# A two-layer recurrent block: transposed output tail, decays from diagonal blocks, half of the expert mixture on GpSimd, negated keys

**Profiler page.** How to read it: one execution, slowest core, us unless ns; L and a number is a source line. 1 busy time by engine, 2 the same in 40 slices (tenths; PEclk the granted TensorE clock), 3 DMA queues, 4 the chain that set the end, 5 groups by cost and what they waited for, 6 DMA issues and landing times.

```text
span 219.0 us, 4330 instructions; the slowest of 8 cores (216.2 to 219.0 us)
## 1 busy us (share of the span) xinstructions
PE 196.1 (90%) x1500; PEld 128.3 (59%) x1500; DVE 148.8 (68%) x429; ACT 125.9 (58%) x290; POOL 47.3 (22%) x53
## 2 busy tenths in 40 slices
PE   5999999976969999999998997799998999999862
PEld 2656555545747686775654665576585544474551
DVE  2594956676687387887875655546576379989963
ACT  3246305339946558557559949845477684963380
POOL 2037150003343000124424302341000000035100
PEclk9999859995899999999999999999999999999975
DMA  6942499610000000212410200000000000000001
GB/s 132 301 187 96 148 331 299 203 36 0 3 0 6 1 0 3 96 40 102 119 75 10 49 3 3 0 3 1 1 3 0 0 0 0 0 0 3 3 0 48
DMA packets 5157, 12.63 MB, mean 58 GB/s; under 512 B 880, under 2 KB 1424, under 8 KB 4880
## 3 DMA queue, kind: packets, MB, share of 16 engines
q1 hardware_dynamic: 5136, 12.36, 18.0%
HBM read 6.82 MB, written 0.26 MB: 32 GB/s over the span
## 4 chain that ended last, share of the span: by engine, by line
PE 59%; DVE 25%; issue 6%; DMA 3%; ACT 3%; POOL 1%; SPq 1%; DVEq 1%; ACTq 0%
DVE MS L1295 5%; PE bank L582 5%; PE quad L636 4%; PE bank L414 4%; PE bank L673 4%; PE bank L479 3%; PE bank L555 3%; DMA MS<-tables 3%; PE bank L494 3%; PE quad L658 3%; DVE heads L1585 3%; PE bank L436 3%; PE bank L437 3%; PE bank L512 2%; DVE nmax L1392 2%
## 5 line engine op out<-in xcount | busy, mean ns | idle before, releaser
L1635 POOL TENSOR_TENSOR QK<-QK,swapped 128x512 f32<-128x512 f32 x16 | 20.4, 1288 | 53.4 <-DMA swapped<-sines 53.4
L1000 ACT ACTIVATE MS<-MS,fnm 128x128 f32<-128x128 f32 x64 | 24.9, 390 | 9.4 <-DVE fnm L1303 8.6
L1661 POOL TENSOR_TENSOR MS<-MS,frs 128x512 f32<-128x512 f32 x16 | 16.7, 1041 | 53.7 <-DVE frs L1306 53.7
L1295 DVE CUSTOM_DVE_ANT_0 MS<-bank,W,qn 128x128 f32<-128x128 f32 x64 | 18.6, 348 | 9.3 <-PE bank L494 7.9
L1392 DVE TENSOR_REDUCE nmax<-quad 128x4 f32<-128x1024 f32 x16 | 18.8, 1219 | 3.2 <-PE quad L636 3.0
L962 ACT ACTIVATE squares<-bank 128x512 f32<-128x512 f32 x16 | 9.6, 598 | 17.5 <-DVE sines L1262 17.3
L1073 ACT ACTIVATE PT<-quad 128x1024 f32<-128x1024 f32 x16 | 15.5, 1017 | 4.4 <-PE quad L658 3.8
L494 PE MATMUL bank<-QK 64*64 64x64 f32 (+2 forms) x256 | 14.6, 285 | 3.2 <-DVEq L1302 3.2
L414 PE MATMUL bank<-W 128*128 128x256 f32 x48 | 15.8, 427 | 1.3 <-ACTq L965 0.8
L494 PEld LDWEIGHTS bank<-QK 64*64 64x64 f32 (+1 forms) x256 | 10.6, 156 | 8.0 <-issue 5.5
L512 PE MATMUL bank<-W,MS 128*128 128x128 f32 x64 | 11.0, 297 | 4.4 <-DVEq L1302 1.8
(11 more groups left out here) (217 smaller groups left out, 426.9 us busy)
## 6 DMA issues: line engine op xcount, KB each, us to landing
swapped<-sines SPq DMA_DIRECT2D x32, 128.0 KB, 2.1
W<-w SPq DMA_DIRECT2D x1, 1562.0 KB, 15.6
W<-w SPq DMA_DIRECT2D x1, 1561.5 KB, 9.6
V<-V SPq DMA_DIRECT2D x8, 128.0 KB, 2.4
W<-w SPq DMA_DIRECT2D x1, 793.5 KB, 4.8
W<-w SPq DMA_DIRECT2D x1, 594.5 KB, 9.7
W<-w SPq DMA_DIRECT2D x1, 544.0 KB, 8.7
W<-w SPq DMA_DIRECT2D x2, 256.0 KB, 6.6
```

The costliest lines, as they stand in the source:

```text
L1000: m = A(P, P, ACT.Exp, bias=pair_rows(fnm, b, s)[:, i:i + 1], accum_out=pair_rows(fsum, b, s)[:, i:i + 1])
L1295: dve.tensor_tensor_reduce(pair(MS, b, s)[:, c], t[:, a:a + 128], wt("band")[:, i % 2 * 128:i % 2 * 128 + 128], qn[:, 2 * b + i % 2, h:h + ...
L1635: gp.tensor_tensor(QK[:, p, :, tokens(b)], QK[:, p, :, tokens(b)], swapped[:, b, k % NSIN, :, :], ALU.add)\
L1661: gp.tensor_tensor(P, P, pair_rows(frs, b, s - 1).unsqueeze(2).to_broadcast([128, 4, 128]), ALU.mult)\
```

**Old kernel.**

| | before |
|---|---|
| median time | 220.76 us (lowest 219.8) |
| time of the profiled execution, and its span on the slowest core | 220.79 us, 219.0 us |
| spans of the 8 cores | 216.2 to 219.0 us |
| busy: TensorE, VectorE, ScalarE, GpSimd | 196.1 us (90%), 148.8 (68%), 125.9 (58%), 47.3 (22%) |
| chain that ended last, by engine | TensorE 59%, VectorE 25%, waiting for nothing shown 6%, DMA 3%, ScalarE 3% |
| DMA | 12.63 MB, mean 58 GB/s |

**Reference program.**

```python
xn = layernorm(x)
s = latent_attention(xn)                 # 16 heads of 8
g = silu(local_transformer(xn))          # depth 2, 8 heads of 64, window 64
x = x + s * g
# in local_transformer, for each head:   q, k = l2norm(q) * qs, l2norm(k) * ks, then rotary
sim = 8 * q @ k.T ; sim[outside the window] = -max ; attn = softmax(sim) ; o = attn @ v

xn = layernorm(x)
# state space, 4 heads of 64, 128 states
z, xBC, dt = split(xn @ in_proj.T) ; xs, B, C = split(silu(conv4(xBC)))
dt = softplus(dt + dt_bias) ; dA = exp(-exp(A_log) * dt)
S_t = dA_t * S_(t-1) + (dt_t * xs_t) outer B_t ; y_t = S_t @ C_t + D * xs_t
y = y * silu(z) ; y = y * rsqrt(mean(y * y) + 1e-5) * norm_w
s = xn + y @ out_proj.T
# mixture: the gates are one number per sequence and expert, two of eight are not zero
logits = mean_over_rows(xn) @ gate_w.T + gate_b ; gates = softmax(keep the top 2 of logits)
m = sum over e of gates[e] * gelu(xn @ expert_w[e].T + expert_b[e])
x = x + s * silu(m)
```

**Modification.**

- Tail: the output product is made transposed (channels on partitions). The mean of squares is made with the 128x128 matrix of means, so that it stands on all partitions, and Ln and Exp run on 128x256 for each sequence. VectorE multiplies product, norm and gate and adds the sum in three 128x256 operations; TensorE transposes the result, ScalarE copies it to rows, and the store follows. The transposes of gate and sum are gone.
- Decays: instead of four products with a broadcast column as weights, one product of a block of ones with 512 columns of diagonal blocks. VectorE makes the first set of diagonal blocks, GpSimd the other three.
- Mixture: VectorE adds up sequence 0, GpSimd sequence 1 (a multiplication and an addition for each expert, the first a multiplication alone).
- Weights of the scan are written over the decays.
- Keys are negated through the matrix that spreads their norms and the mask is positive, so that the row minimum is the negated maximum; the separate negation is gone, and each exponential waits for its own block.
- The order of the steps of layer 1 is changed.

```diff
 C_STEPS = [
-    ("c_dt", 0), ("c_expert", 0), ("c_expert", 1), ("c_dt", 1), ("c_conv", 0), ("c_conv", 1), ("c_conv_bc",),
-    ("c_decay", 0), ("c_expert", 2), ("c_decay", 1), ("c_z",), ("c_mix", 0), ("c_rows",), ("c_mix", 1),
-    ("c_weight", 0), ("c_weight", 1), ("c_mix", 2), ("c_weight", 2), ("c_weight", 3), ("c_decay", 2), ("c_decay", 3),
-    ("c_weight", 4), ("c_expert", 3), ("c_state", 0), ("c_state", 1), ("c_state", 2), ("c_state", 3), ("c_mix", 3),
-    ("c_expert", 4), ("c_y", 0), ("c_mix", 4), ("c_y", 1), ("c_expert", 5), ("c_state", 4), ("c_state", 5),
-    ("c_mix", 5), ("c_weight", 5), ("c_expert", 6), ("c_mix", 6), ("c_state", 6), ("c_state", 7), ("c_mix", 7),
-    ("c_squares", 0), ("c_expert", 7), ("c_out", 0), ("c_squares", 1), ("c_gate",), ("c_out", 1), ("c_weight", 6),
-    ("c_end", 0), ("c_end", 1), ("c_rstd",), ("c_weight", 7),
+    ("c_dt", 0), ("c_expert", 0), ("c_expert", 1), ("c_dt", 1), ("c_conv", 0), ("c_conv", 1), ("c_diag", 0),
+    ("c_diag", 1), ("c_conv_bc",), ("c_z",), ("c_diag", 2), ("c_diag", 3), ("c_mix", 0), ("c_decay", 0), ("c_mix", 1),
+    ("c_expert", 2), ("c_expert", 3), ("c_decay", 1), ("c_rows",), ("c_mix", 2), ("c_weight", 0), ("c_decay", 2),
+    ("c_expert", 4), ("c_mix", 3), ("c_weight", 1), ("c_weight", 2), ("c_weight", 3), ("c_decay", 3), ("c_y", 0),
+    ("c_weight", 4), ("c_state", 0), ("c_expert", 5), ("c_state", 1), ("c_state", 2), ("c_state", 3), ("c_expert", 6),
+    ("c_weight", 5), ("c_expert", 7), ("c_state", 4), ("c_state", 5), ("c_mix", 4), ("c_state", 6), ("c_state", 7),
+    ("c_squares", 0), ("c_weight", 6), ("c_weight", 7), ("c_y", 1), ("c_out", 0), ("c_mix", 5), ("c_mix", 6),
+    ("c_out", 1), ("c_rstd", 0), ("c_squares", 1), ("c_mix", 7), ("c_gate",), ("c_rstd", 1), ("c_end", 0),
+    ("c_end", 1),
 ]
...
-        wgt = [per_head(qk_flat[:, 0:FP * TOK]), per_head(V[:, :, :].rearrange("p t d -> p (t d)"))]
+        diag = qk_flat[:, 0:FP * TOK].rearrange("p (k h i t) -> p k h i t", k=NB * MH // 2, h=2, i=2)
...
             def c_decay(k):
 
                 if k == 0:
-                    pe.wait_ge(S["dA"], 1)
+                    pe.wait_ge(S["diag"], 1)
+                else:
+                    pe.wait_ge(S["diag_pool"], k)
                 pe.wait_ge(*bank_free(("m_dA", k)))
                 t, full = bank_to_fill(("m_dA", k))
-                for a in range(2):
-                    bb, h = (2 * k + a) // MH, (2 * k + a) % MH
-                    for i in range(2):
-                        m = mm(t[:, a * SEQ + i * 128:a * SEQ + i * 128 + 128],
-                               dt_dA[:, 2 * bb + i, h:h + 1].to_broadcast([128, 128]), ident, start=True, stop=True)
-                m.then_inc(full, 1)
+                mm(t[:, :], ONE.to_broadcast([128, 128]), diag[:, k, :, :, :].rearrange("p h i t -> p (h i t)"),
+                   start=True, stop=True).then_inc(full, 1)
...
-                mm(o, xd[:, 2 * bb, h, :], wgt[bb][:, h, 0:256], start=True, stop=False)
-                mm(o[:, 128:256], xd[:, 2 * bb + 1, h, :], wgt[bb][:, h, 256:384], start=False,
+                mm(o, xd[:, 2 * bb, h, :], dec[bb][:, h, 0:256], start=True, stop=False)
+                mm(o[:, 128:256], xd[:, 2 * bb + 1, h, :], dec[bb][:, h, 256:384], start=False,
...
-            def c_gate():
-
-                pe.wait_ge(S["c_silu"], 1)
-                pe.wait_ge(*bank_free("gateT"))
-                t, full = bank_to_fill("gateT")
-                for j in range(NT):
-                    m = pe.transpose(t[:, j * 128:j * 128 + 128], gate_c[:, j * 128:j * 128 + 128], ident)
+            def c_squares(bb):
+
+                pe.wait_ge(S["y_squared"], bb + 1)
+                pe.wait_ge(*bank_free(("m_ss", bb)))
+                t, full = bank_to_fill(("m_ss", bb))
+                for j in range(2):
+                    m = mm(t[:, 0:SEQ], wt("mean"), ysq[:, j, bb, :], start=(j == 0), stop=(j == 1))
                 m.then_inc(full, 1)
 
-            def c_squares(bb):
-
-                if bb == 0:
-                    return
-                pe.wait_ge(*bank_free("m_ss"))
-                t, full = bank_to_fill("m_ss")
-                for i in range(NT):
-                    pe.wait_ge(S["y_squared"], i // 2 + 1)
-                    for j in range(2):
-                        m = mm(t[:, i:i + 1], ysq[:, j, i // 2, i % 2 * 128:i % 2 * 128 + 128], wt("mean")[:, 0:1],
-                               start=(j == 0), stop=(j == 1))
+            def c_out(b):
+
+                pe.wait_ge(S["y_gated"], b + 1)
+                for j in range(2):
+                    m = mm(EXPB[b][:, 0:SEQ], outp[:, j, :], ym[:, j, b, :], start=(j == 0), stop=(j == 1))
+                m.then_inc(S["m_out"], 1)
+
+            def c_end(b):
+
+                pe.wait_ge(S["out_T"], 3 * (b + 1))
+                pe.wait_ge(*bank_free(("outT", b)))
+                t, full = bank_to_fill(("outT", b))
+                for j in range(2):
+                    m = pe.transpose(t[:, j * 128:j * 128 + 128], out_T[:, tokens(b)][:, j * 128:j * 128 + 128], ident)
                 m.then_inc(full, 1)
-
...
             def f_exps(l, b, s):
 
                 log_exp()
-                act.wait_ge(S["f_negmax", b], 5 * (l * FP + s + 1))
                 for i in range(4):
+                    act.wait_ge(S["f_negmax", b], 4 * (l * FP + s) + i + 1)
                     P = pair(MS, b, s)[:, i * 128:i * 128 + 128]
-                    m = A(P, P, ACT.Exp, bias=pair_rows(fnm, b, s)[:, i:i + 1],
+                    m = A(P, P, ACT.Exp, scale=-1.0, bias=pair_rows(fnm, b, s)[:, i:i + 1],
                           accum_out=pair_rows(fsum, b, s)[:, i:i + 1])
                 m.then_inc(S["f_exp", b], 1)
...
+            def c_diag(k):
+
+                if k == 0:
+                    log_exp()
+                    act.wait_ge(S["dt_a"], 1)
+                    A(dt_dA, dt_dA, ACT.Exp).then_inc(S["dA"], 1)
+
             def c_conv_bc():
 
-                log_exp()
-                act.wait_ge(S["dt_a"], 1)
-                A(dt_dA, dt_dA, ACT.Exp).then_inc(S["dA"], 1)
                 table_of(ACT.Silu)
...
                 table_of(ACT.Silu)
                 act.wait_ge(S["mixed"], NE)
+                act.wait_ge(S["mixed_pool"], NE)
                 A(gate_c, gate_c, ACT.Silu).then_inc(S["c_silu"], 1)
-                log_exp()
-                act.wait_ge(*bank_filled("gateT"))
-                t, free = bank_to_read("gateT")
-                A(gate_rows[:, :, :].rearrange("p t d -> p (t d)"), t[:, :], ACT.Identity).then_inc(S["gate_rows"], 1)
-                act.wait_ge(S["gate_rows"], 1)
-                act.sem_inc(free, 1)
...
-            def c_rstd():
+            def c_rstd(b):
 
                 log_exp()
-                act.wait_ge(*bank_filled("m_ss"))
-                t, free = bank_to_read("m_ss")
-                A(y_ms[:, :], t[:, 0:NT], ACT.Ln, bias=EPS, scale=0.5).then_inc(S["y_log"], 1)
-                act.wait_ge(S["y_log"], 1)
+                act.wait_ge(*bank_filled(("m_ss", b)))
+                t, free = bank_to_read(("m_ss", b))
+                A(y_r[:, tokens(b)], t[:, 0:SEQ], ACT.Ln, bias=EPS, scale=0.5).then_inc(S["y_rstd"], 1)
+                act.wait_ge(S["y_rstd"], 2 * b + 1)
                 act.sem_inc(free, 1)
-                A(y_ms[:, :], y_ms[:, :], ACT.Exp, scale=-0.5).then_inc(S["y_rstd"], 1)
+                A(y_r[:, tokens(b)], y_r[:, tokens(b)], ACT.Exp, scale=-0.5).then_inc(S["y_rstd"], 1)
+
+            def c_end(b):
+
+                act.wait_ge(*bank_filled(("outT", b)))
+                t, _ = bank_to_read(("outT", b))
+                A(out_rows[:, 2 * b:2 * b + 2, :].rearrange("p t d -> p (t d)"), t[:, 0:SEQ], ACT.Identity)\
+                    .then_inc(S["out_rows"], 1)
...
                         t, a = both[i // 2][0], s % 2 * SW + i % 2 * 128
                         dve.tensor_tensor_reduce(pair(MS, b, s)[:, c], t[:, a:a + 128],
                                                  wt("band")[:, i % 2 * 128:i % 2 * 128 + 128],
-                                                 qn[:, 2 * b + i % 2, h:h + 1], -3.0e38, ALU.add, ALU.max,
-                                                 pair_rows(fmx, b, s)[:, i:i + 1]).then_inc(S["f_negmax", b], 1)
-                    dve.wait_ge(S["f_negmax", b], 5 * k + 4)
+                                                 qn[:, 2 * b + i % 2, h:h + 1], 3.0e38, ALU.add, ALU.min,
+                                                 pair_rows(fnm, b, s)[:, i:i + 1]).then_inc(S["f_negmax", b], 1)
                     if s % 2 == 1:
+                        dve.wait_ge(S["f_negmax", b], 4 * k + 4)
                         for _, free in both:
                             dve.sem_inc(free, 1)
-                    TS(pair_rows(fnm, b, s), pair_rows(fmx, b, s), -1.0, None, ALU.mult).then_inc(S["f_negmax", b], 1)
...
             def c_mix(e):
 
                 if e == 0:
-                    dve.wait_ge(S["gates"], NB)
```

(115 more changed lines are left out.)

**Forecast.** Up to 168 us TensorE was taken to bound the kernel, in layer 1 VectorE to set the end. 220.76 less 1.6 (tail of layer 1) and 1.6 (local attention) gave 217.6 us, range 214.3 to 220.6.

**Effect.** Change in run time: -0.75%.

| | before | after |
|---|---|---|
| median time (9 runs each) | 220.48 us | 218.91 us |
| ratio, 95% interval | | 0.9925, 0.9904 to 0.9947 |
| profiled execution: time, span of the slowest core | 220.79, 219.0 us | 217.63, 215.8 us |
| busy: TensorE, VectorE, ScalarE, GpSimd | 196.1, 148.8, 125.9, 47.3 us | 192.9, 145.6, 126.0, 61.0 us |

The change takes 0.75% off, about 1.65 us (1.57 by the medians). One of the nine times before is 242.48 us, from a slower state of the chip, and stands in the median but not in the ratio. The two spans differ by more (3.2 us), and that must not be read as gain: cores of one program reach layer 1 some 2.3 us apart by the TensorE clock that they were granted, and in the profiled execution before, four cores had the low one. These are lines of the view by core, before first (span and mean granted clock).

The account below looks back on a forecast made before the run.

Parts of the forecast that it names:

- the one for layer 1: Layer 1, the tail: the Silu some 2 us earlier, the stretch behind it 5.6 us against 5.2; gain about 1.6 us.
- The attention gives 1.6 us.: Local attention: negation gone, exponentials start after the first block; ScalarE waited 8.6 us, TensorE 3.2; 1.6 us off the end.
- GpSimd needs about 0.75 us for 256 columns.: Layer 1 on GpSimd: 15 operations on 256 columns at 0.75 us each, estimated between half and whole of 512 columns' cost.
- So VectorE is rid of 3.1 us net, and the Silu comes 2 us earlier.: Layer 1 mixture: eight sums moved take 3.8 us from VectorE, a diagonal set adds 0.69; Silu some 2 us before 210.57.
- Behind the Silu 0.4 us are lost.: Layer 1 after the gate's Silu: 5.2 us passed to the last VectorE operation before, 5.6 us claimed now.
- the chain that the forecast counted: Behind the Silu: two 128x512 operations (1.4), six of 128x256 with hops (3.1), a transpose and ScalarE copy (1.1): 5.6 us.
- GpSimd releases the Silu.: End of layer 1's mixture: GpSimd's last sum, at about 208.5 us, releases the gate's Silu, no longer VectorE.

**Why the forecast of a small gain was right, and which step of it failed.**

The forecast was 217.6 us, 3.2 below 220.76: 1.6 from the local attention and 1.6 from layer 1 (2 us earlier at the gate's Silu, the activation that ends the mixture of experts, and 0.4 lost behind it). Measured were 218.91 against 220.48 us, ratio 0.9925 (0.9904 to 0.9947), a gain of 1.65 us by the ratio. Direction and range held; of the two terms of the sum, the one for layer 1 was wrong.

- *The attention gives 1.6 us.* Right in kind, a little high. With the negated keys alone the kernel took 220.07 against 221.07 us (medians), ratio 0.9943 (0.9918 to 0.9969): 1.26 us by the ratio. ScalarE's wait for the row extremes fell from 8.6 to 4.4 us, in this kernel and in the whole change, and layer 1 started 0.6 to 1.0 us earlier on cores of like clock. This is where the gain of the change comes from. That the size came near is in part luck: 1.6 is half of TensorE's largest single wait (3.2 us), taken without a reason, and that wait fell only to 2.9. On the slowest cores two others, for VectorE too, fell by 0.2 us each, and those for GpSimd rose by 0.6.
- *GpSimd needs about 0.75 us for 256 columns.* Right: it takes 0.61 for a multiplication and 0.72 for an addition when left alone.
- *So VectorE is rid of 3.1 us net, and the Silu comes 2 us earlier.* This step failed. The Silu came 42.42 us into layer 1 instead of 42.93, 0.51 earlier. The forecast took durations measured with the other engine idle and added them up on each engine as if both could run side by side. They do not: VectorE's 128x256 multiply-add, both of whose large operands lie in SBUF, takes 0.48 us alone and up to 1.26 while GpSimd works; seven of them took 0.88 on average, a loss of 2.8 us on VectorE, and a weight product (the decays times the products of B and C) lost 0.41 more. GpSimd's 0.61 became up to 1.11 in turn. With the same operations but VectorE's running sum in PSUM the multiply-adds took 0.48 to 0.49 us and the Silu came at 41.24, 1.18 us earlier; with GpSimd's sums left out it came at 41.36. With the whole mixture back on VectorE it came at 42.62: the move as made is worth 0.2 us.
- *Where the time is lost.* VectorE comes to its second gated product, whose squares ScalarE needs before it can load the table for the Silu, 39.20 us into layer 1; with the whole mixture on VectorE at 39.13, with the running sum in PSUM at 38.04. From there to the Silu it is 3.2 us in the kernel after and with the sum in PSUM alike. So the standstill among the last sums costs hardly anything more (VectorE ends 0.09 us behind the table load); nearly all of the 1.18 us is lost ahead of that product.
- *The rest of the 2 us.* 0.51 came and 1.18 were lost to this conflict; the remaining 0.3 us did not come without it either, because ScalarE's table load (1.28 us, after the last squares) then releases the Silu, 0.85 us behind VectorE's last sum.
- *Behind the Silu 0.4 us are lost.* Right by the medians, 8.53 us to the end of the span against 8.14, but mostly not for the reason given. From the end of the Silu through the chain that the forecast counted it was 5.40 us on the slowest core, against 5.23 before and 5.6 forecast. Two cores before had the lower of TensorE's two clocks (0.50 of full speed, 1.2 GHz) to the end and took 8.45 and 8.51 us behind the Silu; after, all eight had it for the last 4 to 6 us and took 8.50 to 8.64.
- *GpSimd releases the Silu.* Wrong by 0.28 us: GpSimd ended at 207.02, VectorE at 207.30 us.

So layer 1 as a whole went from 51.06 to 50.93 us in the traces, 0.13 us for a tail, decays and a mixture rewritten; on the two cores that had the lower clock to the end before, one of them the slowest, it was 0.4 to 0.6. Timed alone, the new layer 1 had the ratio 0.9971 (0.9942 to 1.0), which does not exclude up to 1.3 us, but the single cores had the same spans with it as before, those of mean clock 0.965 and above 216.4 against 216.35 us, the others 218.4 against 218.45. The main cause of the outcome is thus the edit in the attention (1.26 us when timed alone), with ScalarE's shorter wait and the earlier start of layer 1 beside it; how much of the 1.26 us lies in the clocks that the cores were granted is not shown. The reason that there is no more is the standstill of VectorE and GpSimd against each other (1.1 to 1.2 us).

The trace of the kernel before had shown it: its multiply-adds in the stretch of GpSimd's weight products took 788 ns on average, those behind it 478. The forecast used only the second number. The Trainium skill says in "SBUF — State Buffer", section "Who interferes with whom", that a VectorE instruction with two inputs in SBUF contends with a GpSimd instruction that reads SBUF. In the same section the Trainium skill says that with at most one SBUF input, outside the engine's 2-port modes, there is no contention. In its section "SBUF: two separate sides" the Trainium skill says that of two that contend the one that starts first holds the shared port pair for the whole instruction and the other is blocked. The runs agree on each point: a multiply-add begun at 196.58 us beside GpSimd's product ended 0.28 us behind it (alone it takes 0.48), GpSimd's operation at 201.71 ended 0.47 us behind VectorE's, a scan with an operand in PSUM kept its 0.39 us, and the sum in PSUM its 0.48.

**What to carry to other kernels.**

Before work is moved from VectorE to GpSimd, see where the operands of both lie: here operations on the two engines that read two SBUF operands each took turns, so such durations are added up, not laid side by side. A running sum in PSUM freed VectorE's multiply-adds from it at no extra operation and brought the Silu 1.18 us forward. A group whose mean differs between forms of the same size (788 and 478 ns here) is a sign to look for before anything is moved. And where cores are granted different clocks, starts and lengths are compared between cores of like clock before a gain is put down to an edit.

**What the runs showed of the hardware that was not expected.**

- A conflict that is taken away at one operation moves to the next: with the running sum in PSUM VectorE's two weight products of 128x384 rose from 0.75 to 0.97 us on average (0.55 alone).
- Cores of one execution reached the same point some 2.3 us apart by the granted clock: before, the four granted 1.00 over the first 45 us started layer 1 at 165.04 to 165.54 us, the four granted 0.92 at 167.30 to 167.77. That is more than the whole gain, and the slowest core makes the time.
- The clock reaches the end of the kernel too: TensorE's last four transposes before took 1.06 us on a core that was at 0.50 and 0.72 on one that had 1.00 back.
